# A four-layer vision tower on one core: the order of VectorE's work inside a slot of the mixture-of-experts pipeline

## The chip, the core and the metric

The kernel runs on one NeuronCore of a Trainium2 chip, with TensorE (matmul), VectorE, ScalarE, GpSimd and SyncE, each with its own instruction stream, which meet by semaphores. The metric is the device time of one execution in microseconds; before the change it is 959.09 us, the median of three runs (959.0 to 962.03).

## The reference

64 images of 224 x 224 are turned by a two-level Haar transform and resizing into 64 tokens of width 64 each (4096 tokens). Then four layers follow; each adds an attention-like mixer and a mixture of experts to the tokens, both of the layer-normed tokens:

```python
h = _L0_tok_ref(x, L0_tok_W, L0_tok_b)
h = h + _L0_attn_ref(_layernorm(h), ...)      # sigmoid pair scores
h = h + _L0_ffn_ref(_layernorm(h), ...)       # 8 experts, routed by image, 128 hidden
h = h + _L1_attn_ref(_layernorm(h), ...)      # softmax attention
h = h + _L1_ffn_ref(_layernorm(h), ...)       # 8 experts, routed by token, 64 hidden
h = h + _L2_attn_ref(_layernorm(h), ...)      # cumulative key-value mixing
h = h + _L2_ffn_ref(_layernorm(h), ...)       # 8 experts, 256 hidden
h = h + _L3_attn_ref(_layernorm(h), ...)      # 8 heads, causal linear scores
h = h + _L3_ffn_ref(_layernorm(h), ...)       # 16 experts, 128 hidden
```

Every mixture is computed densely: each expert sees all tokens, its hidden activations are multiplied by the token's weight for this expert (0 for experts not chosen), and the down projections of all experts are added up:

```python
h = act(x @ w1[e] + b1[e]);  out = out + weight[:, e] * (h @ w2[e] + b2[e])
```

## The kernel before, in words

Up to about 245 us the images are loaded, the tokens made, and the first attention is done. The rest is one pipeline over slots, and the change is there.

The 4096 tokens are cut into four groups g of 1024 tokens (two rows of 64 channels on the partitions, 512 columns). BLOCKS lists the 16 pairs (layer n, group g) in order. A block has NCH[n] expert steps: 8, 4, 16 and 16 for the layers 0 to 3. STEPS lists all 176 as (n, g, c), where c is the chunk of 128 hidden units.

An expert step k has five parts. TensorE does the up projection into two PSUM banks (expert_up, L838); ScalarE applies gelu or relu into the buffer HB (expert_act, L886; the profile's rows of L886 are called gelu in this document); for layers 1 to 3 TensorE spreads the routing weights over the partitions into another two banks (weights_spread, L855); VectorE multiplies the two into HW (expert_scale, the product: L896 in layer 0, L901 in the others); and TensorE does the down projection, which accumulates over the steps of a block (expert_down, L874). The up projection of step k waits until the gelu of step k-1 is done; the spread of step k waits for the product of k-1; the gelu of k waits for the product of k-2, the product of k for the down of k-2. HB and HW have two buffers each.

Around the steps run threads, which are written as generators with one piece per yield: finish (takes a block's result, L922 or L919, transposes it back, L908, adds it, L927, and does the layer norm), a1, a2, a3 (the mixers of layers 1 to 3, one per group, with the layer norm and the routing at their end), and setup. A layer norm is a head on VectorE (a reduction L621 and a centring L623), a square on ScalarE (L630), a variance reduction on VectorE (L634), a power on GpSimd (L639) and a scale on VectorE (L658). Its result is transposed by TensorE (L984). In mixer 3 the scores (L1354) are masked on VectorE (L1462) and used by TensorE in mixed (L1365), whose result ScalarE copies (L1428); ScalarE copies the queries at L1422.

The order is fixed when the program is written. plan() walks over slots t = 0, 1, 2, ... and decides which slot holds an expert step and in which slot each thread reaches each offset; it knows PSUM banks, and no durations. A piece that a generator yields at offset o runs in the slot that plan() gave to o. The same slot holds the pieces of several engines. Inside a slot each engine has its own order:

- TensorE: up of step k, down of the step of slot t-2, spread of step k, then the pieces of the threads.
- ScalarE: the pieces of the threads, then the gelu of step k.
- VectorE: the pieces of the threads, then the product of step k.
- GpSimd: pieces only.

The threads of finish come first, then setup, then the mixers in the order of their blocks. Some pieces of two engines have the same offset. In a3 the mask has the offsets at+3 and at+5, and so has mixed, which waits for it. The scale and the transposes of the normed tokens have one offset, too (10 in a1, 15 in a2, 22 in a3). The square has the offset after the head's, and the variance that of the square (in a3 the one after).

Of the kernel before, what the change touches and what calls it, by code (L numbers as in the profile page):

```python
# [32 lines left out]
def build(nc, a, out):  # L33
    ctx = ExitStack()
    with ctx:
# [476 lines left out]
        STEPS = [(n, g, c) for n, g in BLOCKS for c in range(NCH[n])]  # L512
        STEP_IN = {t: k for k, t in enumerate(SLOT)}
# [20 lines left out]
        def threads(eng, setup, mixers, finish):  # L534
            out = [Thread(("finish", n, g), finish(eng, m, n, g)) for m, (n, g) in enumerate(BLOCKS)]
            out.append(Thread(("setup", 0, 0), setup(eng)))
            for n, g in BLOCKS:
                if n > 0:
                    out.append(Thread((n, n, g), mixers[n - 1](eng, g)))
            return out  # L540
# [347 lines left out]
        def expert_scale(v, k):  # L888
            n, g, c = STEPS[k]
            v.wait_ge(s_hact, k + 1)  # L890
            if k >= 2:
                v.wait_ge(s_down, k - 1)
            if n == 0:
                v.wait_ge(s_wb, 1)
                image_w = PS[:, BB, c * NI + 16 * g:c * NI + 16 * g + 16].unsqueeze(2).broadcast_to([P, 16, NT])
                nc.vector.tensor_tensor(HW[:, k % 2, :].rearrange("p (i t) -> p i t", t=NT),  # L896
                                        HB[:, k % 2, :].rearrange("p (i t) -> p i t", t=NT), image_w, ALU.mult).then_inc(s_scaled, 1)
            else:
                v.wait_ge(s_spread, SPREADS[k])
                spread_w = PS[:, BB:BB + 2, :].rearrange("p b t -> p (b t)")  # L900
                nc.vector.tensor_tensor(HW[:, k % 2, :], HB[:, k % 2, :], spread_w, ALU.mult).then_inc(s_scaled, 1)  # L901
# [607 lines left out]
        def blocks_dve(v):  # L1509
            running = threads(v, setup_dve, (a1_dve, a2_dve, a3_dve), finish_dve)  # L1510
            for t in range(SLOTS):
                for thread in running:
                    thread.run(t)
                if t in STEP_IN:
                    expert_scale(v, STEP_IN[t])

        def blocks_pool(p):
            running = threads(p, setup_pool, (a1_pool, a2_pool, a3_pool), finish_pool)
# [54 lines left out]
        @block_.vector  # L1573
        def _(v):
            tok_dve(v)
            ln_dve(v, 0, H, XA, lambda q: v.wait_ge(s_h0, q + 1))
            a0_dve(v)
            ln_dve(v, 1, H, XA, lambda q: v.wait_ge(s_h1ld[q // 2], 32))
            pooled_dve(v)
            blocks_dve(v)  # L1580
# [137 lines left out]
```

## Time and profile before

| | us |
| --- | --- |
| median of 3 runs | 959.09 |
| the profiled execution | 958.48 |
| its span, first to last instruction | 956.6 |
| TensorE matmul busy | 746.0 (78%) |
| VectorE busy | 552.9 (58%) |
| ScalarE busy | 413.3 (43%) |
| GpSimd busy | 219.0 (23%) |
| mean granted clock of TensorE, share of full speed | 0.868 |

Busy shares are means over stages with different limits, so a change in one stage is read from this stage. In a row of the timeline the number in brackets is the idle time of the engine in front of the instruction, and the arrow names what ended it. A row without brackets had no idle time in front of it.

### The profile page before, as it was taken

The page shows a single profiled execution, that of the slowest core. Times are in us where ns is not written, and L with a number is a line of the kernel's source. Part 1 is how long each engine was busy: PE and PEld are TensorE (multiplying, and loading weights), DVE is VectorE, ACT ScalarE, POOL GpSimd, SP SyncE. Part 2 cuts the span into 40 slices and gives each one's busy share as a digit, 9 for nine tenths or more (in the row PEclk, how much of TensorE's full clock was granted, in tenths as well). Part 3 has the DMA queues.
Part 4 walks back from the last instruction along what each step waited for, and adds up shares of the span by engine and source line. Part 5 has one row for each costly group of instructions (what it writes and reads, how often), then busy time and mean ns, then how long its engine had stood idle before and what let it go on. Part 6 is the DMA issues. An engine that isn't in the chain of part 4 may idle for free. (4 is left out here: it accounts for less than half of the span.)

```text
span 956.6 us, 12257 instructions
## 1 busy us (share of the span) xinstructions
PE 746.0 (78%) x4858; PEld 291.5 (30%) x4858; DVE 552.9 (58%) x928; ACT 413.3 (43%) x476; POOL 219.0 (23%) x247
## 2 busy tenths in 40 slices
PE   0646866635688877686698888999999999989993
PEld 0214511234322333343442332333333333322220
DVE  0106388534367787768467676565655746575563
ACT  0101499912244644352333534545454454443451
POOL 9204577505112232202202202000000000202022
PEclk9857789885599997697578997999999999998997
DMA  9993000040000000000000000000000000000000
GB/s 245 268 251 78 1 1 1 1 89 1 0 1 0 1 1 1 1 2 0 1 1 1 1 1 1 1 1 1 1 1 2 1 1 1 12 1 6 6 11 12
DMA packets 13881, 24.04 MB, mean 25 GB/s; under 512 B 10281, under 2 KB 10839, under 8 KB 12672
## 3 DMA queue, kind: packets, MB, share of 16 engines
q1 hardware_dynamic: 7968, 15.47, 6.5%
q0 software_dynamic: 2512, 6.31, 2.7%
q10 hardware_dynamic: 3344, 1.47, 0.8%
q8 instruction: 39, 0.64, 0.3%
q14 instruction: 18, 0.15, 0.1%
HBM read 21.15 MB, written 2.10 MB: 24 GB/s over the span
## 5 line engine op out<-in xcount | busy, mean ns | idle before, releaser
L886 ACT ACTIVATE BIG<-PS,p_b 128x1024 f32<-128x1024 f32 x176 | 196.2, 1115 | 203.4 <-PE PS L838 203.0
L901 DVE TENSOR_TENSOR BIG<-BIG,PS 128x1024 f32<-128x1024 f32 x144 | 175.3, 1217 | 184.1 <-PE PS L855 108.0
L838 PE MATMUL PS<-XM,p_w 64*128 64x512 f32 x704 | 212.2, 675 | 10.8 <-ACT BIG L886 10.8
L874 PE MATMUL PS<-BIG,p_w 128*64 128x512 f32 x704 | 197.7, 641 | 8.7 <-DVE BIG L919 5.4
L638 POOL TENSOR_SCALAR SMALL<-SMALL 128x8 f32<-128x8 f32 x20 | 4.6, 232 | 388.0 <-DVE SMALL L634 387.9
L838 PEld LDWEIGHTS PS<-XM,p_w 64*128 64x128 f32 x704 | 58.7, 197 | 79.8 <-ACT BIG L886 42.6
L354 DVE TENSOR_TENSOR BIG<-XT,PS 128x256 f32<-128x256 f32 (+2 forms) x96 | 63.1, 727 | 27.9 <-ACT XT L318 16.3
L874 PEld LDWEIGHTS PS<-BIG,p_w 128*64 128x64 f32 x704 | 35.8, 138 | 137.9 <-issue 85.7
L328 ACT ACTIVATE BIG<-BIG 128x512 f32<-128x512 f32 (+1 forms) x64 | 74.4, 1254 | 0.0
L282 PE MATMUL PS<-BIG,p_w 128*32 128x512 f32 (+3 forms) x512 | 49.2, 494 | 28.0 <-ACT BIG L328 27.9
L392 POOL TENSOR_TENSOR BIG<-XT 128x768 f32<-128x768 f32 (+1 forms) x32 | 54.0, 1690 | 30.4 <-PE PS L282 20.1
L896 DVE TENSOR_TENSOR BIG<-BIG,PS 128x1024 f32<-128x1024 f32 x32 | 39.0, 1220 | 32.9 <-ACT BIG L886 27.5
L172 PE MATMUL PS<-BIG,p_rowmap 112*32 112x448 f32 x128 | 21.0, 801 | 45.0 <-DMA p_I<-in_I 25.1
L855 PE MATMUL PS<-BIG,p_sel 48*128 48x512 bf16 (+1 forms) x224 | 45.1, 399 | 8.1 <-DVE BIG L901 8.0
L222 DVE COPY XT<-PS 112x512 f32<-112x512 f32 x8 | 5.5, 692 | 68.7 <-PE PS L183 68.6
L855 PEld LDWEIGHTS PS<-BIG,p_sel 48*128 48x128 bf16 (+1 forms) x224 | 10.7, 92 | 103.9 <-issue 61.1
L639 POOL TENSOR_TENSOR SMALL<-SMALL,HALFPOW 128x8 f32<-128x8 f32 x20 | 32.8, 1641 | 1.7
L282 PEld LDWEIGHTS PS<-BIG,p_w 128*32 128x32 f32 x512 | 13.5, 118 | 63.6 <-ACT BIG L328 55.3
L209 ACT COPY XT<-PS 128x448 f32<-128x448 f32 x8 | 4.3, 532 | 62.4 <-PE PS L172 62.4
L989 ACT COPY BIG<-PS 128x512 f32<-128x512 f32 x19 | 11.0, 583 | 29.3 <-PE PS L1231 15.9
L139 POOL TENSOR_SCALAR LNS<-LNS 128x8 f32<-128x8 f32 x8 | 4.0, 498 | 84.3 <-DVE LNS L111 83.8
L638 POOL TENSOR_SCALAR LNS<-LNS 128x8 f32<-128x8 f32 x8 | 1.6, 197 | 91.1 <-DVE LNS L634 90.9
(301 smaller groups left out, 1000.5 us busy)
## 6 DMA issues: line engine op xcount, KB each, us to landing
BIG<-in_x SPq DMA_DIRECT2D x8, 1568.0 KB, 22.5
p_w<-in_w POOLq DMA_DIRECT2D x2, 1024.0 KB, 49.6
p_w<-in_w POOLq DMA_DIRECT2D x3, 512.0 KB, 53.7
h_scratch<-H SPq DMA_DIRECT2D x8, 128.0 KB, 2.3
out<-H SPq DMA_DIRECT2D x8, 128.0 KB, 2.5
p_w<-in_w POOLq DMA_DIRECT2D x2, 256.0 KB, 25.2
H<-h_scratch SPq DMA_DIRECT2D x2, 256.0 KB, 4.9
H<-h_scratch ACTq DMA_DIRECT2D x2, 256.0 KB, 6.1
```

The lines of the kernel that those rows point to most:

```text
L172: ins = nc.tensor.matmul(PS[32 * g:32 * g + 32, u % 2, 0:448], w["rowmap"][:, c, :], IMG[0:112, u % 4, 2 * g:2 * g + 2, c, :], start=c == ...
L282: ins = nc.tensor.matmul(PS[32 * g:32 * g + 32, q, :].rearrange("p (t i) -> p t i", t=8)[:, :, 0:ni], w["w0"][:, k, :], GATE[:, 2 * (k % 2 ...
L328: nc.scalar.activation(g, g, ACT.Sigmoid).then_inc(s_gate, 1)
L354: ins = nc.vector.tensor_tensor(GATE[:, 2 * (k % 2) + hh, 16 * q:16 * q + 16, 0:ni], u, c, ALU.add)
L392: nc.gpsimd.tensor_tensor(GATE[:, 2 * (k % 2) + 1, 16 * q:16 * q + 16, 0:ni], u, c, ALU.add).then_inc(s_preB, 1)
L639: nc.gpsimd.tensor_tensor(stat(st, 3, g), stat(st, 3, g), HALFPOW[:, 0:8], ALU.pow).then_inc(S["rstd"], 1)
L838: ins = nc.tensor.matmul(PS[:, ZB + b, :], w[f"w1_{n}"][r, c * P:(c + 1) * P], XM[r, g * 512:(g + 1) * 512], start=True, stop=True)
L855: ins = nc.tensor.matmul(PS[:, BB + b, :], w[f"sel_{n}"][rows(n, b), e * P:(e + 1) * P], WT3[rows(n, b), g * 512:(g + 1) * 512], start=Tru ...
L874: ins = nc.tensor.matmul(PS[64 * b:64 * b + 64, YB, :], w[f"w2_{n}"][:, c, :], HW[:, k % 2, b * 512:(b + 1) * 512], start=n == 0 and c == ...
L886: nc.scalar.activation(HB[:, k % 2, :], z, GELU[n], bias=w[f"b1_{n}"][:, c:c + 1]).then_inc(s_hact, 1)
L896: nc.vector.tensor_tensor(HW[:, k % 2, :].rearrange("p (i t) -> p i t", t=NT), HB[:, k % 2, :].rearrange("p (i t) -> p i t", t=NT), image_ ...
L901: nc.vector.tensor_tensor(HW[:, k % 2, :], HB[:, k % 2, :], spread_w, ALU.mult).then_inc(s_scaled, 1)
```

## The change

On VectorE, in each slot with an expert step whose chunk c is above 2, the product is issued ahead of the pieces of the threads. In slots whose step has c = 0, 1 or 2 the product stays behind them. Nothing else changes.

```diff
         def blocks_dve(v):
             running = threads(v, setup_dve, (a1_dve, a2_dve, a3_dve), finish_dve)
             for t in range(SLOTS):
+                k = STEP_IN.get(t)
+                first = k is not None and STEPS[k][2] > 2
+                if first:
+                    expert_scale(v, k)
                 for thread in running:
                     thread.run(t)
-                if t in STEP_IN:
-                    expert_scale(v, STEP_IN[t])
+                if k is not None and not first:
+                    expert_scale(v, k)
```

## Rows read from the trace of the kernel before

**Rows 1.** Busy us (x instructions) by stretch: PE, PEld, DVE, ACT, POOL, granted clock, DMA.

```profile
244.00:600.00 356.00, 289.06 (x1752) 122.26 (x1752) 241.21 (x451) 147.24 (x178) 69.71 (x90) 0.82 0.00 1
600.00:824.00 224.00, 215.67 (x1366) 75.47 (x1362) 132.75 (x188) 113.80 (x140) 12.82 (x14) 1.00 0.00 1
```

**Rows 2.** TensorE's waits: total us, times, longest; 600 to 840, then 244 to 600.

```profile
PE PS L870 <- DVE BIG L922: 4.4, 3, 1.5
...
PE PS L855 <- DVE BIG L901: 6.6, 4, 2.8
```

**Rows 3.** Timeline (start us, us, engine, line, instruction) of one slot with a mask.

```profile
605.36 1.22 DVE L901 TENSOR_TENSOR BIG<-BIG,PS 128x1024 f32<-128x1024 f32 x1 [2.22 <-ACT BIG L886]
...
606.50 1.22 DVE L1462 TENSOR_TENSOR WORK<-PS,p_tri 128x1024 f32<-128x1024 f32 x1
...
607.17 1.11 ACT L886 ACTIVATE BIG<-PS,p_b 128x1024 f32<-128x1024 f32 x1 [1.84 <-PE PS L838]
...
608.38 1.09 PE L1365 MATMUL PS<-WORK,XA 64*64 64x256 f32 x16
608.59 1.22 DVE L901 TENSOR_TENSOR BIG<-BIG,PS 128x1024 f32<-128x1024 f32 x1 [0.88 <-PE PS L855]
```

**Rows 4.** Timeline of a slot with a head and a mask.

```profile
634.51 0.68 DVE L621 TENSOR_REDUCE SMALL<-H 128x8 f32<-128x512 f32 x1
...
635.13 1.11 ACT L886 ACTIVATE BIG<-PS,p_b 128x1024 f32<-128x1024 f32 x1 [1.84 <-PE PS L838]
...
635.84 1.22 DVE L1462 TENSOR_TENSOR WORK<-PS,p_tri 128x1024 f32<-128x1024 f32 x1
...
637.20 1.09 PE L1365 MATMUL PS<-WORK,XA 64*64 64x256 f32 x16 [0.79 <-DVE WORK L1462]
```

**Rows 5.** Timeline of slots with a variance, then a scale, before the mask.

```profile
664.25 1.09 PE L1365 MATMUL PS<-BIG,XA 64*64 64x256 f32 x16
664.39 1.22 DVE L901 TENSOR_TENSOR BIG<-BIG,PS 128x1024 f32<-128x1024 f32 x1 [0.28 <-PE PS L855]
...
668.74 0.68 DVE L658 TENSOR_TENSOR XA<-LNB,LNS 128x512 f32<-128x512 f32 x1
669.34 1.22 DVE L1462 TENSOR_TENSOR BIG<-PS,p_tri 128x1024 f32<-128x1024 f32 x1
```

**Rows 6.** Timeline where a copy of the queries follows a square.

```profile
656.62 1.11 ACT L886 ACTIVATE BIG<-PS,p_b 128x1024 f32<-128x1024 f32 x1
...
659.09 1.01 ACT L1422 COPY BIG<-PS 128x1024 f32<-128x1024 f32 x1 [0.30 <-PE PS L1343]
...
660.00 1.12 ACT L886 ACTIVATE BIG<-PS,p_b 128x1024 f32<-128x1024 f32 x1
...
661.79 1.13 PE L838 MATMUL PS<-XM,p_w 64*128 64x512 f32 x4
```

**Rows 7.** Timeline of a head and a square in a block of layer 3.

```profile
870.88 1.11 ACT L886 ACTIVATE BIG<-PS,p_b 128x1024 f32<-128x1024 f32 x1 [1.23 <-PE PS L838]
871.09 0.68 DVE L621 TENSOR_REDUCE SMALL<-XA 128x8 f32<-128x512 f32 x1
...
872.53 0.63 ACT L630 ACTIVATE BIG<-LNB 128x512 f32<-128x512 f32 x1 [0.54 <-DVE LNB L623]
...
873.22 1.11 ACT L886 ACTIVATE BIG<-PS,p_b 128x1024 f32<-128x1024 f32 x1
```

**Rows 8.** Timeline of a slot with scale and transposes.

```profile
847.44 0.65 PE L984 MATMUL PS<-p_I,XA 128*128 128x128 f32 x4
847.65 1.22 DVE L901 TENSOR_TENSOR BIG<-BIG,PS 128x1024 f32<-128x1024 f32 x1 [0.52 <-PE PS L855]
```

**Rows 9.** First and last of TensorE's nine long idle spells; busy times behind the first.

```profile
303.41 1.08 PE L874 MATMUL PS<-BIG,p_w 128*64 128x512 f32 x4 [2.10 <-DVE BIG L919]
...
861.45 1.49 PE L870 MATMUL PS<-BIG,B2S 48*64 48x512 bf16 x6 [3.19 <-DVE BIG L922]
...
304.00:308.00 4.00, 4.00 (x14) 1.23 (x12) 2.41 (x3) 0.71 (x1) 1.42 (x2) 0.60 0.00 0
```

## The prediction

> **What bounds the kernel now.** I read the page first (VectorE is busy 58% of the span, TensorE 78%), then the busy times by stretch, then TensorE's waits, then the slots in order of time. The stretches [rows 1] show two regimes. From 244 to 600 us TensorE is busy 289 of 356 us and VectorE 241: neither is full, and the pieces of attention, normalisation and routing wait for each other. From 600 to 824 us TensorE is busy 215.67 of 224 us at the full granted clock (1.00, 2.4 GHz), and idle 8.3 us, of which 4.4 are three waits at one line that the change does not touch (L870) [rows 2]. The last blocks keep the same rhythm with a slot of 2.34 us [rows 7]. So after 600 us TensorE's order sets the end: whatever makes TensorE wait there is added to the time. VectorE is busy 133 of 224 us there; how much it does is not the question, but when each result leaves it is.
>
> **What the change moves.** No instruction is added or removed. In 128 of 176 expert steps (third member of STEPS above 2: 5 in each of the four blocks of layer 0, 1 in each of layer 1, 13 in each of layers 2 and 3) VectorE issues the product (L896 or L901) before the pieces of the same slot, so each piece waits behind a product which in turn waits for ScalarE's gelu of this step (L886), and this for TensorE's up projection. ScalarE, TensorE and GpSimd keep their orders. VectorE issues no DMA here, so no DMA queue is passed. I walked the planner's table of slots and looked for pieces whose reader sits in the same slot on TensorE, or in the next slot on ScalarE ahead of its gelu. These are the readers that a later piece stops.
>
> **Term 1, the masks (L1462).** In attention 3 TensorE's mixed piece (L1365) sits in the same slot as VectorE's mask, behind up, down and spread. All 16 such slots hold a step with a chunk above 2. Before: the mask starts at 606.50, during the up projection, the mixed matmuls start at 608.38 without a wait, and the product only at 608.59 [rows 3]. After: the product cannot start before 608.59, which is 1.42 us after its gelu started (607.17): it waits for the gelu and the spread. The next VectorE operation starts 1.14 us behind the start of a product (605.36 to 606.50), and L1365 starts 1.36 us behind the start of the mask (635.84 to 637.20 [rows 4]). So L1365 starts at 608.59 + 1.14 + 1.36 = 611.09 instead of 608.38: 2.71 us. Six slots are of this kind: 16.3 us.
> In four others a layer norm's head (L621, L623) is in front of the mask; it takes 1.33 us (634.51 to 635.84). L1365 then starts 1.42 + 1.14 + 1.33 + 1.36 = 5.25 us behind the gelu's start: 635.13 + 5.25 = 640.38 against 637.20, 3.18 us [rows 4]. L1365 had waited 0.79 there; a slot without that wait would lose up to 3.97. I take 3.47 for each of the four: 13.9 us.
> In three a variance reduction is in front (0.60 more): product 664.39 + 1.14 + 0.60 + 1.36 = 667.49 against 664.25, 3.24, together 9.7 us. In three a scale is in front, also 0.60 (668.74 to 669.34), but there TensorE has transposes ahead of L1365, which make it some 0.5 later already: 2.73, together 8.2 us [rows 5].
> Sum of term 1: 48.1 us. TensorE's waits here are at other lines, so I subtract nothing.
>
> **Term 2, the square in front of the gelu.** A head in slot t feeds ScalarE's square (L630), which stands ahead of the gelu of slot t+1. In the last blocks gelus come every 2.34 us (870.88, 873.22 [rows 7]); the head fits between two products. After: gelu start + 1.42 (product) + 1.14 (head) + 1.44 (871.09 to 872.53, square) + 0.69 (next gelu, 872.53 to 873.22) = 4.69 instead of 2.34: 2.35 us, and TensorE's next up waits for that gelu. Three slots, 7.0 us. In blocks 0 the slot is as short, but the product doesn't wait for a spread (0.28 less): 2.07 for two slots, and 1.5 for a pair where VectorE is full anyway, 5.6 us. In three slots of attention 3 the queries' copy follows the square: 656.62 + 1.42 + 1.14 + 1.44 = 660.62, copy 0.6 later, gelu 0.91 behind the copy (659.09 to 660.00 [rows 6]): 662.1; the up after it starts when the gelu has ended, 1.2 later, at 663.3 against 661.79, 1.5 each, 4.5 us. Sum: 17.1 us.
>
> **Term 3, scale and transposes in one slot.** TensorE transposes at 847.44, before the product at 847.65 [rows 8]. After, the scale starts at 847.65 + 1.14 = 848.79, takes 0.68, and the transposes follow 0.1 later at 849.6: 2.1 us. Three slots: 6.5 us.
>
> **Term 4, 500 to 600 us and what the change gives back.** Here products are late today, and TensorE waits for them: 6.6 us at the spread (L855) in four waits [rows 2]. These are what the change removes. But at the same place there are two more same-slot readers (1.7 and 1.2), three squares (4.5 together) and three tanh's behind a routing piece (about 1 each): 10.4 us. Net +3.8; bounds -11 (everything given back, and 4.4 more at other lines) and +10.
>
> **Term 5, the granted clock.** TensorE had nine idle spells of 2.0 us or more at the full clock between 300 and 870 us: the first 2.10 us, the last 3.19 [rows 9]. Behind eight of the nine the granted clock fell to its lower level, 1.2 GHz. After the first it was 0.60 in four microseconds, that is 3.2 of the 4 us at half speed: with TensorE busy, 1.6 us of work lost. The change makes about 24 new spells of 2 to 3.8 us (16 + 3 + 2 + 3). Bounds: none (0) and 21 x 1.6 = 34. One of the nine, 2.27 us behind a full stretch, brought no fall, and the new ones also stand in full stretches: I take half, 12 x 1.6 = 19 us.
>
> **Sum.** 48.1 + 17.1 + 6.5 + 3.8 + 19 = 94.5 us on the profiled execution's own 958.48 us (span 956.6), 1053. The median is 0.6 us above it, so 1053.6.
>
> **Rivals.**
> A, the clock stays up: 75.5 us, 1035. For it: the idle spells between 600 and 824 us, up to 1.5 us long, left the clock at 1.00 [rows 1, 2]. Against: eight of nine longer ones did not. The Trainium skill, "TensorE: Matmul & The Clock Gate", section "What's actually happening", says of modelling that the ramp penalty is under 1% of a typical kernel span; 1% of 956.6 is 9.6 us, and by that the sum would be 1044. The trace's fraction of 0.82 from 244 to 600 us does not agree with it for this kernel.
> B, only the masks count and the rest is absorbed elsewhere: 959.1 + 48.1 = 1007. For: terms 2 to 4 rest on chains through three engines. Against: the 2.34 us rhythm is tight.
> C, the full clock term and the upper end of term 4: 94.5 + 15 + 6 = 115, 1075.
> D, faster. Products leave earlier, so the next spread and the gelu's buffer come earlier; all 11 us of TensorE's waits for products go, and the masks find room: 948. It decides where VectorE's lateness, not its order, holds TensorE, before 600 us. For: the 6.6 us at L855. Against: after 600 us TensorE has 8.3 us of idle time in 224 to give back [rows 1].
> E, no change: TensorE's 96% is not real fullness and 2.7 us a slot disappear in it. Against: L1365 at 608.38 has no idle time in front and is followed by the next group. The Trainium skill, "Perfetto Trace Analysis", section "Identifying the Most-Contended Engine", says that matmul busy share is a poor measure, because matmuls are pipelined, and to look at the weight loads' share; that is 75.47 of 224 us here. By that rule there would be room, and the time would be 959.
>
> **Chances.** Forecast 0.60 (1040 to 1068), A 0.15, B 0.10, C 0.10, D 0.03, E 0.02. So slower 0.95, same 0.02, faster 0.03; 0.3% is about what a measurement of this kernel can tell from no change. The range runs from B's 1007, rounded down to 1005, to 1080, just above C.
>
> **What would show it.** Term 1: L1365 with 16 waits for L1462 of about 2.6 us, hardly any before; product first and mask 1.14 us behind it. Term 2: gelus 4.7 us apart in three places after 830 us. Term 3: waits of L984 for L658 of 2 us. Term 4: fewer waits of L855 for L901. Term 5: a granted clock clearly below 1.00 between 600 us and the end of attention 3. Wrong if L1365 waits for less than 1.5 us each, or if the granted clock stays at 1.00.

## The result, and the profile after

After the change the kernel takes 1126.96 us (median of 4 runs, 1121.15 to 1127.44), beside 959.05 us for the kernel before (4 runs, 958.58 to 962.03). The ratio is 1.1729, with an interval of 1.1684 to 1.1774: 168 us slower. The profiled execution took 1127.44 us, its span is 1125.7 us, 169.1 more than before.

The page of the kernel after gives the busy time of each engine, its share of the span and its instructions:

```profile
span 1125.7 us, 12257 instructions
...
PE 804.7 (71%) x4858; PEld 310.2 (28%) x4858; DVE 553.9 (49%) x928; ACT 414.8 (37%) x476; POOL 219.3 (19%) x247
```

The instructions are the same as before, and VectorE's and ScalarE's busy times too, within 1.5 us. Only TensorE's changed: the same 4858 matmuls were busy 746.0 us before and 804.7 now. That is 58.7 us of work at the lower clock level, and the other 110.4 us are idle time of TensorE. These two numbers can be split by stage. The next two fences are busy times by stretch, with the columns of [rows 1]. The cuts are at the same places of the program, to within a dozen matmuls (less than 1 us): the start of attention 3 and its end. First the kernel before:

```profile
0.00:605.00 605.00, 424.20 (x3022) 186.37 (x3022) 350.10 (x653) 251.91 (x290) 183.61 (x213) 0.81 0.15 38
605.00:831.10 226.10, 217.77 (x1384) 76.16 (x1384) 134.06 (x189) 113.11 (x141) 16.64 (x17) 1.00 0.00 1
831.10:956.60 125.50, 104.03 (x460) 29.02 (x459) 68.70 (x86) 48.31 (x47) 18.77 (x17) 0.92 0.04 9
```

And the kernel after:

```profile
0.00:660.40 660.40, 444.99 (x3034) 194.62 (x3034) 350.91 (x654) 252.34 (x290) 183.92 (x213) 0.79 0.13 34
660.40:987.60 327.20, 251.34 (x1374) 85.83 (x1368) 134.03 (x189) 114.51 (x140) 13.80 (x15) 0.88 0.00 1
987.60:1125.70 138.10, 108.37 (x460) 29.80 (x458) 68.97 (x86) 47.96 (x47) 21.62 (x20) 0.89 0.04 8
```

The stretch's length less its PE busy time is TensorE's idle time. Worked out from the six rows:

| stretch | longer | of it busy (clock) | of it idle |
|---|---|---|---|
| up to attention 3 | 55.4 | 20.8 | 34.6 |
| attention 3 | 101.1 | 33.6 | 67.5 |
| last blocks | 12.6 | 4.3 | 8.3 |
| sum | 169.1 | 58.7 | 110.4 |

The first 245 us or so, which the change doesn't touch, have 2.4 us less idle time in this execution than in the profiled one of the kernel before, so from there to attention 3 the idle time grew by 37.0.

Attention 3, the stretch that was at the full clock and 96% busy, bears 60% of the loss. TensorE's waits in it (engine, tile, line, what it waited for: us in total, times, longest), kernel after, 660 to 988 us:

```profile
PE PS L1365 <- DVE WORK L1462: 22.3, 8, 4.0
PE PS L1365 <- DVE BIG L1462: 20.8, 8, 4.0
...
PE PS L1343 <- DVE H L1468: 7.5, 3, 2.6
PE PS L984 <- DVE XA L658: 6.1, 3, 2.0
PE PS L870 <- DVE BIG L922: 4.4, 3, 1.5
PE PS L1049 <- DVE H L927: 4.4, 2, 2.3
PE PS L1354 <- ACT BIG L1422: 2.8, 2, 1.5
PE PS L1354 <- DVE H L927: 2.3, 1, 2.3
PE PS L1049 <- DVE XA L927: 2.1, 1, 2.1
```

Before, L870 was the largest of them [rows 2]; it has not moved. Above it stand the sixteen waits of the mixed matmuls for a mask. L1343, L1049 and L1354 with VectorE as releaser are waits that the prediction had not counted.

One slot with a mask in order of time (start us, us, engine, line, instruction, in brackets the idle time before it and what ended it), which answers to [rows 3]:

```profile
661.77 1.11 ACT L886 ACTIVATE BIG<-PS,p_b 128x1024 f32<-128x1024 f32 x1 [1.84 <-PE PS L838]
...
663.19 1.22 DVE L901 TENSOR_TENSOR BIG<-BIG,PS 128x1024 f32<-128x1024 f32 x1 [2.01 <-PE PS L855]
664.33 1.22 DVE L1462 TENSOR_TENSOR WORK<-PS,p_tri 128x1024 f32<-128x1024 f32 x1
...
665.69 1.99 PE L1365 MATMUL PS<-WORK,XA 64*64 64x256 f32 x16 [2.64 <-DVE WORK L1462]
...
676.36 1.99 PE L1365 MATMUL PS<-WORK,XA 64*64 64x256 f32 x16 [2.65 <-DVE WORK L1462]
678.27 2.08 PE L838 MATMUL PS<-XM,p_w 64*128 64x512 f32 x4
...
680.28 1.97 PE L874 MATMUL PS<-BIG,p_w 128*64 128x512 f32 x4
```

Gelu 661.77, product 1.42 later, mask 1.14 later, mixed matmuls 1.36 later, after 2.64 us of idle time: the four steps of term 1 to the hundredth. But the mixed matmuls themselves take 1.99 us where they took 1.09, and after the second mask's wait the up projection (L838) takes 2.08 instead of 1.13. This is the lower clock level, which the profile shows again behind each of the two waits.

One of the uncounted waits, same columns. The kernel before, where VectorE drained the bank (L1468) at 652.25, 2.2 us ahead of its next use at L1343, which did not wait:

```profile
652.25 0.42 DVE L1468 TENSOR_TENSOR H<-H,PS 128x256 f32<-128x256 f32 x1
...
654.28 1.11 ACT L886 ACTIVATE BIG<-PS,p_b 128x1024 f32<-128x1024 f32 x1
654.45 1.13 PE L1343 MATMUL PS<-BIG,p_qh 64*128 64x512 f32 x4
```

The kernel after, where the product stands between:

```profile
732.14 1.11 ACT L886 ACTIVATE BIG<-PS,p_b 128x1024 f32<-128x1024 f32 x1
733.29 1.22 DVE L901 TENSOR_TENSOR BIG<-BIG,PS 128x1024 f32<-128x1024 f32 x1 [3.09 <-ACT BIG L886]
734.43 0.41 DVE L1468 TENSOR_TENSOR H<-H,PS 128x256 f32<-128x256 f32 x1
...
734.99 1.13 PE L1343 MATMUL PS<-BIG,p_qh 64*128 64x512 f32 x4 [2.61 <-DVE H L1468]
```

L1343 reads no result of L1468. It writes the PSUM bank that L1468 has just emptied: plan() gives a bank of the ring to its next user in the slot in which VectorE drains it (a bank hand-over), and the claim waits for the drain.

### The profile page after: what moved, and what is told of

Its sections match the earlier page's. It is cut to its first block and busy times, and to the rows that moved or that the text cites. A ratio compares the mean times of both kernels' runs of the same rounds, so it can differ in the third digit from the quotient of the medians.

```text
span 1125.7 us, 12257 instructions
## 1 busy us (share of the span) xinstructions
PE 804.7 (71%) x4858; PEld 310.2 (28%) x4858; DVE 553.9 (49%) x928; ACT 414.8 (37%) x476; POOL 219.3 (19%) x247
## 5 line engine op out<-in xcount | busy, mean ns | idle before, releaser
L838 PE MATMUL PS<-XM,p_w 64*128 64x512 f32 x704 | 234.3, 740 | 27.5 <-ACT BIG L886 27.5
L874 PE MATMUL PS<-BIG,p_w 128*64 128x512 f32 x704 | 212.9, 686 | 6.6 <-DVE BIG L919 5.8
L838 PEld LDWEIGHTS PS<-XM,p_w 64*128 64x128 f32 x704 | 64.7, 214 | 104.8 <-ACT BIG L886 61.0
L328 ACT ACTIVATE BIG<-BIG 128x512 f32<-128x512 f32 (+1 forms) x64 | 74.4, 1255 | 0.0
L855 PE MATMUL PS<-BIG,p_sel 48*128 48x512 bf16 (+1 forms) x224 | 45.0, 399 | 1.4 <-DVE BIG L901 1.4
L855 PEld LDWEIGHTS PS<-BIG,p_sel 48*128 48x128 bf16 (+1 forms) x224 | 10.7, 92 | 100.6 <-issue 67.7
L1365 PE MATMUL PS<-WORK,XA 64*64 64x256 f32 x128 | 14.0, 575 | 22.3 <-DVE WORK L1462 22.3
L630 ACT ACTIVATE BIG<-LNB 128x512 f32<-128x512 f32 x20 | 12.6, 630 | 47.2 <-DVE LNB L623 44.5
L1365 PE MATMUL PS<-BIG,XA 64*64 64x256 f32 x128 | 14.2, 582 | 20.8 <-DVE BIG L1462 20.8
```

The costliest lines, as they stand in the source:

```text
L328: nc.scalar.activation(g, g, ACT.Sigmoid).then_inc(s_gate, 1)
L838: ins = nc.tensor.matmul(PS[:, ZB + b, :], w[f"w1_{n}"][r, c * P:(c + 1) * P], XM[r, g * 512:(g + 1) * 512], start=True, stop=True)
L855: ins = nc.tensor.matmul(PS[:, BB + b, :], w[f"sel_{n}"][rows(n, b), e * P:(e + 1) * P], WT3[rows(n, b), g * 512:(g + 1) * 512], start=Tru ...
L874: ins = nc.tensor.matmul(PS[64 * b:64 * b + 64, YB, :], w[f"w2_{n}"][:, c, :], HW[:, k % 2, b * 512:(b + 1) * 512], start=n == 0 and c == ...
L1365: ins = nc.tensor.matmul(PS[64 * par:64 * par + 64, x + h, block(ii, 256)], XA[r, j, :], OMS[r, par, block(ii, 256)], start=True, stop=True)
```

## The experiments

All use the program of before or after with one edit. A ratio is to the kernel before, run on the same chip in the same job; its median was 956.57 us for the first four, 958.72 for the next four and 959.5 for the last four. A gain or loss that is given with a sign is against that median. An idle spell is one gap between TensorE's matmuls; it is counted as followed by a fall when the granted clock falls before the spell ends or within 2 us behind it. A set of slots is always edited in as

```
FIRST = {...}
first = t in FIRST        # instead of: k is not None and STEPS[k][2] > 2
```

**1. The masks alone.** FIRST holds the 16 slots of attention 3 with a mask.

> The product goes first only in the 16 slots with a mask (L1462), and last in all others. Theory (each idle spell of TensorE costs its own length, and a stretch at the lower clock behind it): the masks' waits were 43.1 us at L1365 in the changed kernel, with 6.1 us at the three transposes in the same slots, against 1.7 before: about +47 us idle; and some 15 spells of over 2 us, each with about 1.5 us of work lost at 1.2 GHz: +23. Together 959 + 70 = 1029 us (1020 to 1040), granted clock between 600 and 900 us clearly below 1.00. Rival 1 (idle time alone counts, the clock does not follow): 1006. Rival 2 (masks are a minor part, the late pieces pile up over all slots): below 1000.

Measured: 1030.96 us, ratio 1.0772 (1.0734 to 1.0810), +74.4. TensorE on its page:

```profile
span 1028.9 us, 12257 instructions
...
PE 773.7 (75%) x4858; PEld 299.7 (29%) x4858; DVE 552.6 (54%) x928; ACT 415.1 (40%) x476; POOL 219.0 (21%) x247
```

72.3 us more of span are 27.7 of lower clock and 44.6 of idle time. Part of both lies in the first 245 us, where the edit changes nothing and the two executions differ all the same (3.0 us more busy, 2.4 less idle). In attention 3 alone it is 47.0 us of idle time and 24.7 of lower clock. The first is term 1; the second is what its waits cost in clock, 1.5 us for each of the 16. Thirteen of the 16 spells were followed by a fall of the granted clock, so a fall cost 1.9. Rival B, by which the masks cost 48 us in all, is refuted.

**2. The bank hand-overs alone.** FIRST holds the 11 slots outside the masks where VectorE empties a bank that TensorE claims in the same slot (27, 50, 79, 81, 108, 114, 124, 130, 140, 146, 156).

> The product goes first only in 11 slots, in which a VectorE piece drains a PSUM bank of the ring that TensorE claims for another thread in the same slot; none of them has a mask. Theory (a bank hand-over stops TensorE as a data dependency does): waits of 2.2 to 3.8 us each at L1343, L1354, L1049, L1104, L1121 and L1205, about 27 us in all, and 1 to 1.5 us each for the clock: 959 + 40 = 999 us (990 to 1008). Rival (the step of the prediction, which looked at data only and saw one reader, in slot 79): 959 + 2 to 4 = 963.

Measured: 982.89 us, ratio 1.0278 (1.0230 to 1.0326), +26.3. Its waits between 240 and 970 us:

```profile
PE PS L1343 <- DVE H L1468: 7.5, 3, 2.6
...
PE PS L1049 <- DVE H L927: 4.4, 2, 2.3
...
PE PS L1354 <- DVE H L927: 2.3, 1, 2.3
...
PE PS L1049 <- DVE XA L927: 2.1, 1, 2.1
```

The same four waits of 16.3 us as in the whole change come from these slots alone. The mechanism is shown; I had expected 999, so the size was too high. In the profiled execution the span grew by 20.2 us and the matmuls were busy 744.6 us, no longer than before. But this execution was the fastest of the four, at a mean granted clock of 0.883; the others had 0.870 to 0.876 and spans up to 6.6 us longer. That these spells cost no clock is therefore true of one execution, and not of the median.

**3. The slots without a reader.** FIRST holds the 80 slots where neither I nor the table of banks found anybody waiting for a piece.

> The product goes first in the 80 slots (34 of them with pieces, 46 without any) where no VectorE piece has a reader in the same slot on TensorE, hands over a bank in it, or is read by ScalarE ahead of the gelu of the next slot. Theory (only such readers cost): 955 to 962 us, no idle spell of TensorE that was not there before. Rival 1 (late pieces cost in themselves, by VectorE's lateness carried from slot to slot): over 970. Rival 2 (the gain that was thought possible, products that no longer hold the spread): 948 to 953.

Measured: 973.31 us, ratio 1.0166 (1.0127 to 1.0204), +16.7. My forecast of 955 to 962 was missed. From the gelu of slot 70 to that of slot 73 its trace is 10.2 us longer than before, and this is where experiments 6 and 7 look.

**4. The clock, in the whole change.** The kernel after, but before each wait for a mask, or before the transposes where these stand ahead of the wait, TensorE repeats the up projection of the running step twice, into banks it writes anyway. This adds 128 matmuls and takes away no wait.

```
+def keep_busy(pe, slot):
+    k = STEP_IN[slot]
+    n, gk, c = STEPS[k]
+    pe.wait_ge(s_hact, k + 1)
+    for _ in range(2):
+        for b in range(2):
+            ...           # the two matmuls of expert_up(k) into ZB + b
...
+    if not (g and b == 0 and two):
+        keep_busy(pe, AT[3, 3, g][HALF_AT[b] + 3 + 2 * two])
     ring.wait_drained(pe, (f"s{b}{two}", 3, g))
```

> The changed kernel, but TensorE repeats the up projection of the slot's step twice (about 2.1 us at full clock; its result is the same and is not used again) after the gelu has read it, in front of the wait for the mask, or for the transposes where these stand in front, in 16 places. The wait itself stays as long. Theory (the clock falls because TensorE is idle): 15 falls go, at 1.5 us each: 1127 - 23 = 1104 us (1095 to 1112), granted clock in the stage of attention 3 higher than the 0.88 of the changed kernel. Rival (the clock does not hang on these spells, or the waits are not the cause of them): 1125 or more, since the repeated matmuls only add work.

Measured: 1102.75 us, ratio 1.1516 (1.1470 to 1.1562): 24 us faster than the kernel after (21.7 when each is taken against the kernel before of its own job), although it does more. As expected, and from 640 to 970 us its granted clock is 0.95.

**5. Squares and tanh's alone.** FIRST holds 17 slots: 12, 20, 28, 29, 76, 80, 82, 86, 92, 93, 97, 115, 131, 147, 163, 173, 189.

> The product goes first only in 17 slots without mask and bank hand-over, in which a VectorE piece (head, routing's first part or the clipping) is read by ScalarE ahead of the gelu of the next slot. Theory (gelu later by the product and the piece, TensorE's next up waits): about 2 us in the eleven slots with a short rhythm and 1 in the others, 25 us idle, and a fall of the clock behind about half of them: 956.6 + 37 = 994 us (982 to 1004). Rival (the prediction's terms for these slots, 17.1 us for the squares and 4 for those before 600 us, without more of the clock): 978.

Measured: 989.1 us, ratio 1.0339 (1.0308 to 1.0371), +30.4, between my 994 and the rival's 978 and nearer to mine. Its waits of TensorE for the gelu's buffer over the whole span:

```profile
PE PS L838 <- ACT BIG L886: 26.9, 32, 2.6
```

Before it were 10.8 us in 30. Its matmuls were busy 746.9 us, so again nearly all of its 28.4 us of span is idle time.

**6. One slot.** FIRST = {70}.

> The product goes first in one slot only, slot 70 (the last step of layer 1, group 2's successor; its VectorE pieces are routing's second part and two pieces of mixer 2). Theory (in a stretch whose slots 71 and 72 have no expert step, the mixers' own chain over VectorE is what the next block waits for, and the product with its wait for the gelu is put into that chain): the next block's first gelu comes 10 us later than in the kernel before, as in the run with 80 slots: 956.6 + 10 = 967 us. Rival (the 10 us there came from the sum of several earlier slots): 956 to 959.

Measured: 968.09 us, ratio 1.0101 (1.0084 to 1.0119), +9.4, for one instruction out of its place. The kernel before, in order of time:

```profile
485.43 1.22 DVE L901 TENSOR_TENSOR BIG<-BIG,PS 128x1024 f32<-128x1024 f32 x1 [2.39 <-PE PS L855]
486.57 0.17 DVE L681 TENSOR_SCALAR RV<-RV 128x8 f32<-128x8 f32 x1
...
488.83 0.68 DVE L1287 SCALAR_TENSOR_TENSOR XT<-XT,PS 128x512 f32<-128x512 f32 x1
...
491.07 1.11 ACT L886 ACTIVATE BIG<-PS,p_b 128x1024 f32<-128x1024 f32 x1 [8.38 <-PE PS L838]
...
492.49 1.22 DVE L901 TENSOR_TENSOR BIG<-BIG,PS 128x1024 f32<-128x1024 f32 x1 [1.44 <-PE PS L855]
```

And with product first in slot 70:

```profile
489.71 1.11 ACT L886 ACTIVATE BIG<-PS,p_b 128x1024 f32<-128x1024 f32 x1 [8.37 <-PE PS L838]
...
491.13 1.22 DVE L901 TENSOR_TENSOR BIG<-BIG,PS 128x1024 f32<-128x1024 f32 x1 [5.83 <-PE PS L855]
492.27 0.17 DVE L681 TENSOR_SCALAR RV<-RV 128x8 f32<-128x8 f32 x1
...
494.54 0.68 DVE L1287 SCALAR_TENSOR_TENSOR XT<-XT,PS 128x512 f32<-128x512 f32 x1
...
495.37 0.59 PE L1049 MATMUL PS<-p_Ib,WS 128*128 128x128 bf16 x4 [3.37 <-DVE XT L1287]
...
499.32 3.68 PE L1215 MATMUL PS<-p_wkrv,BIG 64*128 64x64 f32 x32 [3.36 <-ACT BIG L1262]
```

Before, VectorE did routing and mixer pieces from 486.57 on, in the time in which the gelu of this step was still 4.5 us away. With the product in front it sits idle for 5.83 us and then begins them. Their readers are not in the same slot but in the next two, which hold no expert step at all. So TensorE has little to do between the piece and its reader, and it waits 3.37 us at L1049, where it had not waited, and 3.36 us at L1215, where it had waited 0.98. Together this is 5.75 us more of idle time. The rest is clock: the matmuls of L1215 take 3.68 us instead of 2.00, and over this stretch TensorE was busy 4.4 us more.

**7. The slots without a reader and without a chain.** As 3, less the five that are the last product-first step, or the last but one, ahead of a run of slots without an expert step (30, 31, 42, 57, 70): 75 slots.

> The 80 slots without readers, less five (30, 31, 42, 57, 70) which lie directly ahead of slots without expert steps, or in the mixers' chain there. Theory: nothing is left that waits, 953 to 959 us; what the order can give back (TensorE's waits for late products, 6.6 us before 600 us) would show as up to 4 us. Rival (readers two or more slots away still cost): over 963.

Measured: 957.05 us, ratio 0.9986 (0.9958 to 1.0014): no change. Experiment 3 had cost 16.7 us and this one gains 1.7, each against its own kernel before, so the five slots cost 18.4 us, of which slot 70 alone 9.4. And 75 products that may leave early bring nothing that can be measured in the median. The twelve executions lie further apart than those of the kernel before, though (952.3 to 965.4 us beside 957.1 to 961.4, granted clock 0.867 to 0.891), and the profiled one, the slowest, has some 5 us more idle time of TensorE. Where this comes from was not looked into.

**8. The kernel before, kept busy.** No product moved. In the 25 slots from 32 to 72 without an expert step TensorE repeats the last up projection once.

```
+elif 32 <= t < 73:
+    keep_busy(pe, max(x for y, x in STEP_IN.items() if y < t))
```

> The kernel before, with one repeated up projection (1.06 us at full clock, its result unused) on TensorE in each of the 25 slots between 32 and 72 that have no expert step. Theory (idle spells bring the lower clock, and between 345 and 505 us TensorE is at it for 80 us, which costs some 30 us of work): less time at the lower clock, but 27 us of added matmuls, most of them in idle time: 945 to 965 us, granted clock from 345 to 505 us higher. Rival (the added work costs its own time and gives nothing back): 975 to 985.

Measured: 953.83 us, ratio 0.9911 (0.9881 to 0.9942). Busy times from 345 to 505 us, first the kernel before:

```profile
345.00:505.00 160.00, 118.97 (x919) 61.89 (x918) 107.93 (x231) 61.15 (x82) 28.53 (x35) 0.75 0.00 1
```

and kept busy:

```profile
345.00:505.00 160.00, 134.84 (x1032) 62.84 (x1034) 110.39 (x234) 62.04 (x84) 29.33 (x36) 0.90 0.00 1
```

The granted clock rose from 0.75 to 0.90, and the time fell by 1% only: in this stretch VectorE is busy two thirds of the time. That TensorE waits for VectorE instead, and so keeps little of what it gains, would explain it, but was not tested.

**9. The clock, in the masks alone.** Experiment 1 with the edit of experiment 4.

> As the run with the product first in the 16 mask slots alone, but TensorE repeats the up projection twice in front of each wait for a mask (or for the transposes ahead of it). The waits stay as long as there. Theory (the masks' 72 us were some 47 us of idle time and some 25 us of lower clock): 1031 - 23 = 1008 us (1000 to 1016), granted clock from 600 to 900 us near 0.98 instead of 0.91. Rival (the clock's share is small, the 72 us are waiting alone): 1025 or more.

Measured: 1011.03 us, ratio 1.0548 (1.0524 to 1.0572), 20 us faster than experiment 1 (22.9 when each is taken against its own kernel before). Busy times from 600 to 900 us, experiment 1 and then experiment 9:

```profile
600.00:900.00 300.00, 244.69 (x1395) 84.12 (x1394) 135.26 (x190) 118.34 (x143) 15.31 (x16) 0.91 0.00 1
```

```profile
600.00:900.00 300.00, 274.61 (x1598) 95.20 (x1595) 145.55 (x201) 124.63 (x150) 18.51 (x19) 0.98 0.01 2
```

Clock 0.91 against 0.98, with the order of products and masks the same, and the wait as long: in one such slot the product starts at 615.88, the mask at 617.02 and the mixed matmuls at 618.39 us, 1.14 and 1.37 apart as in experiment 1. The idle spells that the added matmuls fill are what lowered the clock.

**10. All but the masks.** `and t not in MASKED` added to the condition: 112 steps.

> The changed kernel with the product last again in the 16 mask slots; first in the other 112. Theory (the parts add up, since TensorE's order sets the end and each spell is its own): 1127 - 72 = 1055 us (1046 to 1062). Rival (late masks hide part of the other late pieces, or the other way round, so that parts overlap): over 1070 or under 1040.

Measured: 1051.73 us, ratio 1.0975 (1.0947 to 1.1002), +92.2. With experiment 1 it makes 166.6 of the 168 us: the two parts add.

**11. Read in the same slot, the four left.** FIRST = {77, 84, 95, 167}.

> The product goes first only in the four slots 77, 84, 95 and 167, in which TensorE reads the result of a VectorE piece in the same slot (transposes of a normed tile, or of a product of mixer 2) and no mask or bank stands. Theory: 1.2 to 2.2 us idle each, 7 us, and the clock behind three of them, 4 us: 958.7 + 11 = 970 us (964 to 976). Rival (they find other waits there already and cost nothing): 959 to 961.

Measured: 964.51 us, ratio 1.0058 (1.0039 to 1.0077), +5.0, half of the 11 that I expected. The three waits that I had counted are there (L1231 for L1298 2.6 us, L984 for L658 2.0 each in slots 84 and 167); what hides the rest was not tried.

**12. The kernel before, kept busy at more places.** Experiment 8, with the same repetition in slots 18, 26 and 171 ahead of the wait for the expert output's drain, in slot 77 ahead of the spread, and twice ahead of the transposes of slot 95.

> The kernel before with a repeated up projection in the 25 slots without a step, and more of them in five long idle spells of TensorE: ahead of the down projections that wait for L919 or L922 (slots 18, 26, 171), of the spread in slot 77 and, twice, of the transposes in slot 95. Theory (each of these spells brought a fall of the clock worth 1.6 us): 953.8 - 6 = 948 us (942 to 953). Rival (falls come from elsewhere or the repeats delay the work behind them): 954 to 958.

Measured: 950.32 us, ratio 0.9896 (0.9873 to 0.9920). It beats both kernels, by 1% the one before; beside experiment 8 (0.9911) the intervals overlap, so what the added places bring beyond it is not shown.

## Why the prediction was wrong

The direction was right and the size was not: 1053.6 forecast, range 1005 to 1080, measured 1126.96. The sum had 75.5 us of idle time and 19 us of clock. The profile has 110.4 and 58.7. So 34.9 us of the miss are waits and 39.7 are clock. Two steps failed: the list of who waits for a late piece, and the number of falls of the clock.

The idle time adds up over the experiments. Span growth less growth of PE busy time is 44.6 us in experiment 1, 21.6 in 2, 12.5 in 3, 27.5 in 5 and 3.4 in 11: together 109.6, beside 110.4 of the whole change. The next table has the same two quantities, idle and busy, by stretch. Each is more than in the kernel before, in us, with cuts at the same matmuls; the first 245 us are left out.

| experiment | idle to attention 3 | idle in it | idle after it | busy to attention 3 | busy in it | busy after it |
|---|---|---|---|---|---|---|
| 2, banks | 6.9 | 14.5 | 0.0 | -5.4 | 3.1 | -0.3 |
| 3, no reader | 14.4 | -0.2 | 1.0 | 0.5 | 1.6 | -0.8 |
| 5, squares and tanh's | 14.9 | 5.8 | 6.2 | -0.2 | 0.3 | 3.1 |
| 11, same slot | 2.1 | 0.0 | 1.9 | 1.4 | 0.0 | 1.5 |
| sum of these four | 38.3 | 20.1 | 9.1 | -3.7 | 5.0 | 3.5 |
| 10, all but the masks | 37.0 | 20.7 | 8.2 | 19.2 | 8.0 | 4.1 |
| 1, the masks | -0.1 | 47.0 | 0.0 | 0.1 | 24.7 | 0.0 |
| the whole change | 37.0 | 67.5 | 8.2 | 19.2 | 34.3 | 4.4 |

**Term 1, the masks: right.** In attention 3, L1365 waits 43.1 us in 16 spells; with the three transposes at L984 that stand ahead of it in the slots with a scale (6.1 us) it is 49.2, less the 1.7 of before at the same line 47.5; experiment 1 alone has 47.0. Predicted 48.1. The four slots with a head wait 3.97 each, the upper end of what I had worked out and not the 3.47 that I took.

**Term 2, the squares: right in mechanism and nearly in size.** After 988 us there are three waits of L838 for the gelu, 6.2 us in all, beside 7.0 predicted. One of them in order of time, answering to [rows 7]:

```profile
1034.07 1.12 ACT L886 ACTIVATE BIG<-PS,p_b 128x1024 f32<-128x1024 f32 x1 [1.23 <-PE PS L838]
...
1035.50 1.22 DVE L901 TENSOR_TENSOR BIG<-BIG,PS 128x1024 f32<-128x1024 f32 x1 [0.52 <-PE PS L855]
...
1036.64 0.68 DVE L621 TENSOR_REDUCE SMALL<-XA 128x8 f32<-128x512 f32 x1
...
1038.07 0.63 ACT L630 ACTIVATE BIG<-LNB 128x512 f32<-128x512 f32 x1 [2.88 <-DVE LNB L623]
...
1038.61 1.10 ACT L886 ACTIVATE BIG<-PS,p_b 128x1024 f32<-128x1024 f32 x1
...
1039.76 1.13 PE L838 MATMUL PS<-XM,p_w 64*128 64x512 f32 x4 [2.05 <-ACT BIG L886]
```

The gelus are 4.54 us apart where I had worked out 4.69. The queries' share, L1354 for L1422, is 4.3 us (the 2.8 shown, and a third wait of 1.5), predicted 4.5. The squares and tanh's before attention 3 (5.6 of this term, and 7.5 counted in term 4) come to 14.9 us of idle time in experiment 5, predicted 13.1; it holds 17 slots where I had counted 16.

**Term 3, scale and transposes: right in the waits.** L984 waits 2.0 us once after 988 us and 4.0 us more than before between 244 and 660: 6.0 of 6.5. Not every such wait is lost in full, though: experiment 11 holds four of the five slots with such a reader (the three of this term and two of term 4, 9.4 us together), and it has 4.0 us more idle time.

**Term 4 failed, the chain before 600 us.** I had put +3.8 us on it, with bounds of -11 and +10. The waits of L855 for a product (6.6 us [rows 2]) are indeed gone from 244 to 660 us. But between 244 us and attention 3 TensorE has 37.0 us more idle time, where the terms that fall there (5.6 of term 2, 3.8, and 4.3 of term 3) make 13.7. The table above says what they left out: 6.9 us are the bank hand-overs below, and 14.4 are slots for which I had found no reader at all. The bounds came from readers in the same slot and from squares. A piece can also be late for a reader one or two slots on, if these slots hold no expert step that would cover it. Five slots stand ahead of such a gap. By experiments 3 and 7 they cost 18.4 us of time; of the 14.4 us idle, 9.1 are theirs, 5.8 of them slot 70's. The mechanism was read in the trace for slot 70 alone (experiment 6), and where the other 5.3 us come from is open. And the 6.6 us that I had set against the losses are not to be seen: the four parts add up to the idle time of the whole without them, and 75 early products bring nothing.

**A step was missing: who waits for a bank.** "I looked for pieces whose reader sits in the same slot": I looked for readers of data. In 11 more slots (I had counted one of them, slot 79, for a reader of data) the piece empties a PSUM bank, and the waiting instruction is the next writer. In attention 3 these are four lines of the waits, 16.3 us; experiment 2 shows them alone, 21.6 us of idle time and +26.3 in the median.

**Term 5 failed, the clock.** I took 12 falls at 1.6 us, 19 us; it is 58.7. The price of a fall was nearly right: 1.9 us in experiment 1, where I can read it best. The number of falls was wrong, for two reasons. From 244 us on the two traces have 16 and 55 idle spells of 2 us or more, 9 and 47 of them begun at the full clock: 38 new ones instead of 24, since the missed steps above make them too. And so was "half of them". One of nine had brought no fall [rows 9], and I let this one count as much as the eight; in the kernel after, 41 of the 47 were followed by a fall, which is the share of eight in nine that the kernel before had shown. These are 33 new falls, at 1.8 us each, instead of 12. In attention 3, where 18 of 23 were followed by one, all 16 spells in the slots with a mask were among the 18, and the other five stand in front of L1343 and L1049. Why these five brought none is open. Rival A (the clock stays up, 1035) fell with it. The granted clock of attention 3 went from 1.00 to 0.88, and experiments 4 and 9 show that this is a cost of its own and not a reading of the idle time: matmuls without use, put into the spells, give back some 20 to 24 us each.
The Trainium skill, "TensorE: Matmul & The Clock Gate", section "What's actually happening", says of modelling that the ramp penalty is under 1% of a typical kernel span. Beside rival A it stood as a bound on what the clock can cost. The trace does not agree with such a bound: the lower clock costs 58.7 of 1125.7 us more than in the kernel before, 5%, and the measurement decides. The same section's sentence that the default is throttled and activity releases the throttle agrees with experiments 4, 8, 9 and 12: in experiment 8 the granted clock from 345 to 505 us is 0.90 with the added matmuls and 0.75 without.

**What the clock leaves open.** The profiles of experiments 2, 3, 5 and 11 each show TensorE as busy as before (744.6, 746.0, 746.9 and 746.2 beside 746.0), while experiment 10, which holds them all, shows 779.4. Their idle times add (65.0 beside 64.3); their clock costs don't. Part of this is which execution was profiled: of each of the four it was the fastest one, of experiment 10 the slowest. In medians the four make 78.4 us and experiment 10 makes 92.2. Since the idle times agree, the 14 us between them are most likely clock. The table shows where: after the start of attention 3 the four make 8.5 us of clock beside 12.1, but ahead of it -3.7 beside 19.2. In experiments 2 and 5 the matmuls from 345 to 505 us of the kernel before were busy 5 to 6 us less than there. Why the added spells raise the clock's cost in this part only when all are together was not tried; one execution was profiled of each. Nor is the share of spells with a fall the same everywhere: of the spells begun at the full clock it is 11 of 21 in the profile of experiment 2, 15 of 19 in that of 5, and 26 of 31 in that of 10.

**The rivals.** E (no change) was refuted by the result, and B (1007) by experiment 1, in which the masks alone cost 74.4 us, and by experiment 10, in which the rest was not absorbed. For E stood the Trainium skill, "Perfetto Trace Analysis", section "Identifying the Most-Contended Engine", by which TensorE's room is judged by the weight loads' share and not by matmul busy share. In attention 3 TensorE's waits came through at full length all the same, so its 96% there did mean that there was no room. C (1075) had the right direction, as its bounds for term 5 did, and stopped at the spells I had counted. The range failed because each bound was one on the size of a counted effect, and none stood for effects not counted.

## What to carry to other kernels

When an instruction is put in front of others on an in-order engine, list for each one behind it three kinds of waiters: who reads its result, who writes the buffer or bank it empties, and who needs it in the next slots if these hold no other work. Price an idle spell of about 2 us or more on TensorE at more than its own length, here 2.6 to 4.0 us of wait at a mask plus some 1.5 us of slower matmuls behind it. Where such a spell can't be removed, repeating a matmul in it can give back the clock's part (20 to 24 us here, where the masks cost 74 us), and it is worth trying on a kernel that is otherwise finished (1% here).

## What the runs showed of the hardware

In attention 3 the kernel after has 23 idle spells of TensorE of 2.0 to 4.0 us; 18 were followed by a fall of the granted clock to 1.2 GHz, in a stretch that before the change, with spells up to 1.5 us, had stayed at 2.4 GHz throughout [rows 1]. All 16 spells of 2.0 to 4.0 us in the slots with a mask were among the 18. Shorter spells can be followed by a fall, too: in the kernel before, the clock fell at 543.7 us behind spells of 1.5, 0.7 and 0.4 us that stood within 6 us, and in experiment 10 at 752.6 us, in attention 3, behind a single one of 1.4 us. One moved instruction (experiment 6) cost 9.4 us, 1% of the kernel. And matmuls whose results nobody uses made the kernel faster four times: by some 20 and 24 us with the product first in the slots with a mask, and by 5 and 9 us in the kernel before.
